# Node products with 64 and 32 weight columns in place of 96

**Trace summary.** The page is one execution under the profiler, slowest core; times in us unless marked ns, Lnnn a source line. Parts: engine busy times, 40 slices in busy tenths (PEclk is TensorE's granted clock), DMA queues, the critical chain, the costliest instruction groups (busy, mean ns, idle before and its releaser), DMA issues. The chain is left out here.

```text
span 16725.7 us, 275687 instructions
## 1 busy us (share of the span) xinstructions
PE 10150.1 (61%) x48596; PEld 7773.2 (46%) x48596; DVE 8749.8 (52%) x25571; ACT 3385.8 (20%) x11240; POOL 12054.5 (72%) x12771
## 2 busy tenths in 40 slices
PE   4555555544444554455566666666666777777779
PEld 3444444444444444444444444444444555555559
DVE  5555555556555555555544444444444555555557
ACT  1222222222000000000222222222222222222221
POOL 6777777774777777777477777777777777777770
PEclk6666665666555555555688888888888999999999
DMA  2111111113111111111111111111112333333334
GB/s 42 16 16 16 16 15 15 15 15 74 15 15 15 15 15 15 15 15 15 29 43 43 43 43 43 43 43 43 43 43 49 69 69 69 69 69 69 69 68 129
DMA packets 1853840, 653.67 MB, mean 39 GB/s; under 512 B 1571308, under 2 KB 1684428, under 8 KB 1853006
## 3 DMA queue, kind: packets, MB, share of 16 engines
q0 software_dynamic: 401952, 415.23, 11.3%
q1 hardware_dynamic: 1449608, 236.31, 9.0%
q10 hardware_dynamic: 2246, 1.77, 0.1%
HBM read 535.79 MB, written 149.80 MB: 41 GB/s over the span
## 5 line engine op out<-in xcount | busy, mean ns | idle before, releaser
L1123 PE MATMUL conv_agg<-conv_wx,conv_hot 128*128 128x193 f32 (+1 forms) x12544 | 3960.9, 491 | 3954.0 <-DVE conv_wx L1047 3954.0
L1123 PEld LDWEIGHTS conv_agg<-conv_wx,conv_hot 128*128 128x128 f32 x12544 | 3282.6, 309 | 4632.0 <-DVE conv_wx L1047 3490.9
L1479 POOL DMA_INDIRECT backward_rows<-flow_bwd,flow_idx x3136 | 3079.0, 982 | 959.0 <-issue 956.0
L1013 POOL DMA_INDIRECT conv_rows<-h_rows,conv_srci x3136 | 2958.6, 943 | 1047.2 <-issue 920.1
L1490 POOL DMA_INDIRECT flow_qp<-qp_rows,flow_srci x3136 | 2999.6, 956 | 961.9 <-issue 802.6
L1013 POOL DMA_INDIRECT conv_rows<-in_x,conv_srci x3136 | 2962.6, 945 | 995.0 <-issue 937.8
L1693 PE MATMUL flow_hid_p<-flow_qp,ident 128*128 128x512 f32 x1568 | 1076.0, 774 | 1554.3 <-DMA flow_qp<-qp_rows,flow_srci 1552.6
L1039 DVE TENSOR_TENSOR Z<-Z,conv_agg 64x193 f32 (+1 forms) x1568 | 518.3, 331 | 2825.3 <-PE conv_agg L1123 2822.8
L1625 ACT ACTIVATE flow_hot_t<-flow_hot_p 128x512 f32<-128x512 f32 x784 | 468.4, 597 | 5835.5 <-PE flow_hot_p L1676 5835.5
L1047 DVE TENSOR_TENSOR conv_wx<-conv_rows,conv_wgt_p 128x768 f32<-128x768 f32 (+1 forms) x1568 | 1392.6, 888 | 480.0 <-DMA conv_rows<-h_rows,conv_srci 340.6
L1095 ACT ACTIVATE conv_wgt_p<-conv_logw 128x24 f32<-128x24 f32 (+1 forms) x1568 | 301.5, 192 | 6377.4 <-DVE conv_logw L1074 6377.4
(11 more groups left out here) (313 smaller groups left out, 14578.8 us busy)
## 6 DMA issues: line engine op xcount, KB each, us to landing
Z<-backward_rows SPq DMA_DIRECT2D x334, 264.0 KB
bwd_rows<-backward_rows SPq DMA_DIRECT2D x196, 264.0 KB
conv_rows<-in_x,conv_srci POOLq DMA_INDIRECT x3136, 2.4
conv_rows<-h_rows,conv_srci POOLq DMA_INDIRECT x3136, 2.4
flow_qp<-qp_rows,flow_srci POOLq DMA_INDIRECT x3136
backward_rows<-flow_bwd,flow_idx POOLq DMA_INDIRECT x3136
conv_srci<-edges_src SPq DMA_DIRECT2D x1568, 2.0 KB
conv_dsti<-edges_dst SPq DMA_DIRECT2D x1568, 2.0 KB
```

Of the source, the lines that this page charges most:

```text
L1013: pool.indirect_dma_start(out=rows[u][:, j, :], out_offset=None, in_=table[:, :], in_offset=bass.IndirectOffsetOnAxis(ap=srci[u][:, j:j + ...
L1123: last = nc.tensor.matmul(agg[u][:, 0:W], hot[u][:, j, :], wx[u][:, j, :], start=(j == 0), stop=(j == T - 1))
L1479: pool.indirect_dma_start(out=bwd_dram[:, :], out_offset=bass.IndirectOffsetOnAxis(ap=idx[u][:, j:j + 1].bitcast(U32), axis=0), in_=bwd[u] ...
```

**Starting point.**

| what | value |
|---|---|
| median of 3 runs | 16,733.08 us |
| the profiled execution | 16,727.49 us, span 16,725.7 us |
| TensorE, busy over the span | 10,150.1 us (61%) |
| VectorE, busy over the span | 8,749.8 us (52%) |
| GpSimd, busy over the span | 12,054.5 us (72%) |
| mean granted TensorE clock | 0.73 |
| first product of `out1` / last | 4011.9 / 4095.4 us |
| first product of `out2` / last | 8107.1 / 8194.9 us |
| one matmul record of 96 columns (L1231), median | 275 ns |
| one of 32 columns (L1810), mean in 16,654 to 16,670 / 16,690 to 16,710 us | 267 / 383 ns |
| TensorE's wait for copied operands (`out_turned`) in both stages | 1.5 us |

**Task.**

```python
def gmm_conv(x, edge_index, edge_attr, g, mu, sigma, root, bias):
    src, dst = (edge_index[0], edge_index[1])
    xg = (x @ g).reshape(n, k, cout)
    xj = xg[src]
    d = edge_attr[:, None, :] - mu[None, :, :]
    w = jnp.exp(-0.5 * jnp.sum(d * d / (EPS + sigma[None] ** 2), axis=-1))
    msg = jnp.einsum('eko,ek->eo', xj, w)
    agg = jax.ops.segment_sum(msg, dst, num_segments=n)
    cnt = jax.ops.segment_sum(jnp.ones((msg.shape[0],), x.dtype), dst, num_segments=n)
    agg = agg / jnp.clip(cnt, 1.0)[:, None]
    return agg + x @ root + bias

h = jax.nn.elu(batch_norm(gmm_conv(x, ..., g1, mu1, sigma1, root1, b1), gam1, bet1))
h = batch_norm(gmm_conv(h, ..., g2, mu2, sigma2, root2, b2), gam2, bet2)
s = batch_norm(gmm_conv(x, ..., gs, mus, sigmas, roots, bs), gams, bets)
```

**Patch.**

`weights[n]` is `w1a`, `w1b` (`OW` = 64) or `w2a`, `w2b` (`OW` = 32). The products read only the first `OW` columns of the weight tiles and write as many columns of the bank. The tiles, their clearing, the transposes and the copies stay.

```diff
                 for n, (a, b) in enumerate(cuts):
-                    wn = weights[n][0:b - a, :]
+                    wn = weights[n][0:b - a, 0:OW]
                     last = nc.tensor.matmul(bank[u][:, OUT:OUT + wn.shape[1]], turned[u][0:b - a, n, :], wn,
                                             start=(n == 0), stop=(n == len(cuts) - 1))
                 last.then_inc(done[u], 1)
```

**Effect.** About level: a run takes 0.42% more time than it did.

The changed kernel takes 16,798.87 us (median of 5 runs, 16,778.03 to 16,802.58) against 16,718.19 us for the kernel before in the same series (5 runs): a ratio of 1.0042 with a 95% interval of 1.0032 to 1.0053. It is slower, by about 70 us by the ratio. The profiled execution of the changed kernel is its fastest run: 16,778.03 us, span 16,776.2 us.

What follows compares the result with a forecast made beforehand. The prediction took TensorE to pace the two product stages, with a pair costing nearly the same at fewer columns. An upper estimate of 4 us saved, counted as about 1 us, led to 16,733 us, range 16,712 to 16,768.

Steps and rivals of the forecast that it cites:

- no change that can be measured: Whole kernel: the likeliest outcome, 16,733 us, range 16,712 to 16,768, with a 0.80 chance of staying within 0.2%.
- TensorE sets the pace of these stages: Two node-product stages, 84 and 88 us: TensorE busy 26.94 of 29 us at full clock, VectorE 16.11, ScalarE 14.87.
- a load-and-multiply pair costs nearly the same with fewer columns: Product stages: about 0.105 us a product at full clock, 0.185 at half; narrowing saves at most 0.005 us each.
- The bound: At most 0.005 us saved a product, from 32-column pairs in the last stage: 0.10 us each at full clock.
- the sum: Both product stages: 4 x 98 products each, upper estimate 4 us saved, counted as about 1 us.
- a side case for the second stage alone: Second product stage: clock rises later or never, some 88 blocks cost 32 us more, kernel about 16,765 us.
- any slower end: Whole kernel slower by over 0.2%, chance 0.16; strongest way there was a late or missing clock rise.
- a saving that I had put at 1 us: Both product stages: expected gain from fewer columns, about 1 us counted, under an upper estimate of 4 us.

**Why the prediction was wrong.**

The cause of the measured slowdown is TensorE's granted clock. With products of 64 and 32 columns in place of 96, both product stages run at 1.2 GHz from beginning to end, while before they had risen to 2.4 GHz within some 5 and 16 us. That made them 33.2 and 29.4 us longer, 62.6 us together; the whole kernel went from 16,718.19 to 16,798.87 us, ratio 1.0042. The prediction had expected no change that can be measured: 16,733 us, range 16,712 to 16,768. The cause is shown by three changes, each made alone to the changed kernel. With the first stage's products back at 96 columns, that stage rose again and took 84.0 us, while the second stayed at half clock and 117.3 us, and the kernel took 16,760.83 us, 26.8 us more than before. With a burst of 20 throwaway matmuls ahead of each stage (kernel 16,777.18 us) the 64-column products of the first ran at full clock and took 80.6 instead of 116.7 us; those of the second, with 32 columns, met the full clock, lost it within some microseconds and took 115.2 us. With one throwaway matmul added to each block, both stages stayed at half clock and took about 155.5 us when it had 16 columns (kernel 16,875.49 us), and rose to full clock and took 110.2 and 114.1 us when it had 256 (kernel 16,786.96 us).

Point by point:

- That TensorE sets the pace of these stages was right: in the changed kernel it is busy for 28.00 of 28 us while ScalarE is busy for 10.20 us. It is also why the clock's loss reached the end in full; the time between the two stages and that of the flow behind them moved by 0.5 us and less.
- That a load-and-multiply pair costs nearly the same with fewer columns (at most 0.005 us less a product) held at half clock: a block took 1.19 us with 32 columns, 1.20 us with 96. It held for 64 columns at full clock too: with the burst, 218 records took 30 us, 0.83 us a block against 0.84 us. For 32 columns at full clock it was off. The bound came from the node MLP, whose pairs of 32 columns follow each other at 0.10 us. In the product stage with the burst the block took 0.70 us, where it took 0.79 us with 96 columns: 0.02 us a product. This was a gain that the changed kernel never saw, since it had no full clock there. The Trainium skill, in "TensorE: Matmul & The Clock Gate", section "Back-to-back issue gap", says that the spacing of matmuls in a stream of loads and multiplies is set by both operations; the unmoved 1.19 us block, whose loads stayed as they were, agrees.
- The step that failed was the clock: the sum kept the granted clock of before in both stages, without a reason for it, and treated its loss as a side case for the second stage alone, at 32 us and about 16,765 us in all, with 0.16 for any slower end. The mechanism was named, and its size in that stage was about right, 29.4 us. But it was what happened, and it took the first stage too, for another 33.2 us, a term that the sum did not have. The two losses together pass the upper end of 16,768 us; with the 32 us of one stage the range would have held.
- The busy share could not have told. Before the change TensorE's records filled 8.00 of 8.00 us at 0.50 and 26.94 of 29 us at 1.00; in the changed kernel they fill 28.00 of 28 us at 0.50. The same Trainium skill page, section "What's actually happening", has TensorE throttled to 1.2 GHz by default, and has its activity release the clock to 2.4 GHz. This case agrees on the two levels, but the profile's busy records did not tell which one a stage had: with the 16-column matmul they filled 50.00 of 50.00 us at 0.50, with the 256-column one 30.00 of 30.00 us at 1.00. The measurement decides. What differed between these two kernels was the number of columns in one matmul of each block.

What stays open is how the clock behaves between the sizes that ran, whether 64 columns hold a full clock, and 32 lose it, in every execution (each was seen in the one profiled execution of the kernel with the burst), and whether the columns alone make that difference: the two stages also differ in their transfers and in the rows of their second cut.

**What to carry to other kernels.**

Columns that multiply zeros can be worth more than they cost. Here they cost 0.01 us a block at half clock and at most some 0.09 us at full clock, and with them both stages rose to full clock, which without them they did not. Before such padding is cut, look at the granted clock of the very stretch, not the kernel's mean (0.73 before, 0.72 after), and ask whether the columns that remain will still raise it. Where a short stage is paced by TensorE, a loss of the clock can cost far more than the columns ever did: 62.6 us here against a saving that I had put at 1 us.

**What the runs showed of the hardware.**

- A stage can be at 0.50 while the profile has TensorE busy for 50.00 of 50.00 us, as with the added 16-column matmul: full records do not mean a full clock.
- Raising the clock and keeping it can differ. The first stage with 64 columns stayed at 0.50 for 116.7 us when it began there, and stayed at 1.00 for 80.6 us after a burst.
- Adding work shortened a stage: 256 more f32 columns a block took the two stages from 116.7 and 117.2 us to 110.2 and 114.1 us.
- The node MLP, the same code in every kernel, took 45.4 us in the changed kernel's profile, 58.6 us before and 68.0 us in the kernel with the second stage alone narrow, at clocks of 1.00 and 0.50 in different parts. That is about as large as the spread between the runs of one kernel (16,745.90 to 16,770.63 us for the last of them); single profiles of such a kernel are compared stage by stage.
